# Cross attention with the values as the stationary operand and the probabilities scaled ahead of the product

## The edit

The values (128 x 64 of one head) become the stationary operand, and the turned probabilities (256 columns) stream. The two heads of a pair u are written to partitions 0 to 63 and 64 to 127 of one bank, so the heads come out turned, and `turn_heads` and the column of ones are gone. The row sums now come from the accumulating output of the exponential on ScalarE; VectorE inverts them, and GpSimd multiplies the probabilities by the inverse before they are turned. Scores run three steps ahead instead of two, with four probability buffers instead of three. Heads are split into high and low parts pair by pair in the loop, and much of the output projection moves into the loop.

```diff
         @block.gpsimd
-            pool.memset(va[:, :, :, XD], 1.0).then_inc(s["ones_set"], 1)
...
+            def normalise(n):
+                pool.wait_ge(s["sums_inverted"], n + 1)
+                pool.tensor_tensor(pp[:, n % PB], pp[:, n % PB], rc[:, n % PB].unsqueeze(2).to_broadcast([P, QT, S]),
+                                   ALU.mult).then_inc(s["probs_normalised"], 1)
...
         @block.tensor
             def turn(n):
-                pe.wait_ge(s["probs_exp"], 2 * (n + 1))
+                pe.wait_ge(s["probs_normalised"], n + 1)
...
-            def values(n):
-                u, hp = n // 2, n % 2
+            def values(u):
                 j, b = u // 2, u % 2
-                pe.wait_ge(PT[n % 2], n // 2 + 1)
-                if hp == 0 and u >= 2:
-                    pe.wait_ge(s["heads_normalised"], u - 1)
-                for qt in range(QT):
-                    for kt in range(QT):
-                        at = (hp * QT + qt) * VW
-                        ins = pe.matmul(O2[u % 2][:, at:at + VW], pt[:, n % 2, kt * S + qt * P:kt * S + (qt + 1) * P],
-                                        va[:, b * QT + kt, 2 * j + hp, :], start=kt == 0, stop=kt == QT - 1)
+                for hp in range(2):
+                    pe.wait_ge(PT[hp], u + 1)
+                if u >= 2:
+                    pe.wait_ge(s["heads_low"], u - 1)
+                for kt in range(QT):
+                    for hp, rows in enumerate(own_rows):
+                        ins = pe.matmul(O2[u % 2][rows, 0:S], va[:, b * QT + kt, 2 * j + hp, :],
+                                        pt[:, hp, kt * S:(kt + 1) * S], start=kt == 0, stop=kt == QT - 1)
                 ins.then_inc(s["values_ready"], 1)
-            def turn_heads(i):
...
+            def project_out(b, k):
+                pe.wait_ge(s["heads_low"], 2 * k + b + 1)
...
+                for i, t in enumerate(range(b * QT, (b + 1) * QT)):
+                    ins = split_matmul(pe, RB[t], [heads(part, k)[:, t * P:(t + 1) * P] for part in range(2)],
+                                       [w[:, k, :] for w in W["wo"]], k == i == 0, k == ET - 1 and i == QT - 1)
...
+            for n in range(AHEAD):          # AHEAD, PB = 3, 4
+                scores(n)
             for n in range(NHD + 1):
-                if n + 2 < NHD:
-                    scores(n + 2)
+                if n + AHEAD < NHD:
+                    scores(n + AHEAD)
                 if n < NHD:
                     turn(n)
                 if next_projection(n):
                     project(*next_projection(n))
-                if n >= 1:
-                    values(n - 1)
...
+                if n == NHD:
+                    project_out(1, 4)
+                    project_out(1, 5)
+                if n >= 2 and n % 2 == 0:
+                    values(n // 2 - 1)
+                if 23 <= n < 30:
+                    project_out(0, n - 23)
+                if NHD - 2 <= n < NHD:
+                    project_out(1, 2 * (n - NHD + 2))
+                    project_out(1, 2 * (n - NHD + 2) + 1)
+            project_out(1, 6)
+            project_out(0, 7)
+            project_out(1, 7)
...
         @block.scalar
+            for n in range(NHD + AHEAD + 1):
+                if n >= AHEAD and n - AHEAD < NHD and (n - AHEAD) % 2 == 0:
+                    place_probs(n - AHEAD)
+                if n < NHD:
+                    for qt in range(QT):
+                        act.wait_ge(s["scores_masked"], 2 * n + qt + 1)
+                        act.activation(pp[:, n % PB, qt, :], pp[:, n % PB, qt, :], ACT.Exp, bias=nm[:, n % PB, qt:qt + 1],
+                                       scale=-1.0, accum_out=sums[:, n % PB, qt:qt + 1]).then_inc(s["probs_exp"], 1)
...
+                if n >= 5 and n % 2:
+                    high((n - 5) // 2)
...
         @block.vector
+            def invert(n):
+                dve.wait_ge(s["probs_exp"], 2 * (n + 1))
+                dve.reciprocal(rc[:, n % PB], sums[:, n % PB]).then_inc(s["sums_inverted"], 1)
-            def normalise(u):
-                j, b = u // 2, u % 2
...
-            def low(i):
+            def low(u):
+                j, b = u // 2, u % 2
+                dve.wait_ge(s["heads_high"], u + 1)
+                part_low(dve, heads(1, j)[:, b * S:(b + 1) * S], O2[u % 2][:, 0:S],
+                         heads(0, j)[:, b * S:(b + 1) * S]).then_inc(s["heads_low"], 1)
```

More of the change, by code:

```diff
@@ L33 @@
 ET = XI // P
-VW = XD + 1
 AH, AKV, AD = 16, 4, 16
@@ L785, in stage_cross @@
         qst, kst = sb("qst", [P, 2, 2, GN], FR), sb("kst", [P, 2, 2, GN], FR)
-        ql, kh, kl = sb("ql", [P, GN], FR), sb("kh", [P, GN], FR), sb("kl", [P, 2, GN], FR)
+        ql, kh, kl = sb("ql", [P, GN], FR), sb("kh", [P, GN], FR), sb("kl", [P, GN], FR)
         klst = KL
-        va = sb("va", [P, GT, XH, VW])
-        pp = sb("pp", [P, 3, QT, S])
-        nm = sb("nm", [P, 4, QT])
+        va = sb("va", [P, GT, XH, XD])
+        AHEAD, PB = 3, 4
+        pp = sb("pp", [P, PB, QT, S])
+        nm, sums, rc = sb("nm", [P, PB, QT]), sb("sums", [P, PB, QT]), sb("rc", [P, PB, QT])
         pt = sb("pt", [P, 2, 2 * S])
-        rc = sb("rc", [P, 2, QT, 2])
-        ot = sb("ot", [P, GT, XI])
+        first_heads = sb("first_heads", [P, 2, ET // 2, GN], FR)
         PJ, S3, T2, O2 = ps[0], ps[1:4], ps[4:6], ps[6:8]
@@ L799, in stage_cross @@
         NV = GT * 2
-        EARLY = (NHD - 6, NHD - 4, NHD - 2, NHD)
-        TB = (PJ, PJ, PJ, PJ, T2[0], T2[1], PJ, T2[0])
-        RB = (*S3, O2[0])
+        RB = [bank[:, i * D:(i + 1) * D] for bank in (PJ, S3[2]) for i in range(QT)]
         SIZE = {n: W[n][0].shape[1] * W[n][0].shape[2] for n in LATE}
@@ L807, in stage_cross, with heads @@
         block = own.enter_context(nc.Block())
-        def heads(part, t):
-            x = ((eh, el)[part][:, t * 4 * P:(t + 1) * 4 * P] if t < 2 else K[("uh", "ul")[part]][:, t - 2, :])
-            return x.rearrange("p (k n) -> p k n", k=4)
+        def heads(part, j):
+            if j < ET // 2:
+                return first_heads[:, part, j, :]
+            if j < ET // 2 + KD:
+                return (eh, el)[part][:, (j - ET // 2) * GN:(j - ET // 2 + 1) * GN]
+            return K[("uh", "ul")[part]][:, j - ET // 2 - KD, :]
         def bank_of(j, which):
@@ L822, in next_projection @@
         def next_projection(n):
-            if n % 4 == 1 and n // 4 + 2 < ET:
+            if n % 4 == 0 and n // 4 + 2 < ET:
                 return n // 4 + 2, 0
-            if n % 4 == 3 and n // 4 + 3 < ET:
+            if n % 4 == 2 and n // 4 + 3 < ET:
                 return n // 4 + 3, 1
@@ L853, in _ @@
                         sp.dma_start(klst[j % 2][rows, hp, :].bitcast(F32),
-                                     kl[own_rows[hp], j % 2, :].bitcast(F32)).then_inc(ML[j % 2], 16)
+                                     kl[own_rows[hp], :].bitcast(F32)).then_inc(ML[j % 2], 16)
                 sp.wait_ge(s["q_low"], j + 1)
@@ L861, in _ @@
         def _(pool):
-            pool.memset(va[:, :, :, XD], 1.0).then_inc(s["ones_set"], 1)
[L863 to L866, removed]
+            def normalise(n):
+                pool.wait_ge(s["sums_inverted"], n + 1)
+                pool.tensor_tensor(pp[:, n % PB], pp[:, n % PB], rc[:, n % PB].unsqueeze(2).to_broadcast([P, QT, S]),
+                                   ALU.mult).then_inc(s["probs_normalised"], 1)
+            for n in range(NHD):
+                normalise(n)
+                if n % 4 == 3 and n // 4 < len(SPLIT):
+                    i = n // 4
+                    name, k = SPLIT[i]
+                    pool.wait_ge(w["cross_high"], i + 1)
+                    pool.tensor_tensor(piece_of(W[name][1], name, k, SIZE[name]), piece_of(RAWS[name], name, k, SIZE[name]),
+                                       piece_of(W[name][0], name, k, SIZE[name]).bitcast(F32),
+                                       ALU.subtract).then_inc(w["cross_low"], 1)
         @block.tensor
@@ L914, in turn @@
                         ins = pe.transpose(T2[n % 2][:, kt * S + qt * P:kt * S + (qt + 1) * P],
-                                           pp[:, n % 3, qt, kt * P:(kt + 1) * P], ident)
+                                           pp[:, n % PB, qt, kt * P:(kt + 1) * P], ident)
                 ins.then_inc(s["probs_turned"], 1)
-            def values(n):
-                u, hp = n // 2, n % 2
+            def values(u):
                 j, b = u // 2, u % 2
-                pe.wait_ge(PT[n % 2], n // 2 + 1)
-                if hp == 0 and u >= 2:
-                    pe.wait_ge(s["heads_normalised"], u - 1)
-                for qt in range(QT):
-                    for kt in range(QT):
-                        at = (hp * QT + qt) * VW
-                        ins = pe.matmul(O2[u % 2][:, at:at + VW], pt[:, n % 2, kt * S + qt * P:kt * S + (qt + 1) * P],
-                                        va[:, b * QT + kt, 2 * j + hp, :], start=kt == 0, stop=kt == QT - 1)
```

(112 more changed lines are left out.)

## The program it belongs to

```python
# x: 8 sequences of 256 tokens, 256 features; 16 heads of 64
def _L0_xattn_ref(q, k, v, attn_mask, Wq, Wk, Wv, Wo, num_heads):
    def proj_heads(x, W):
        y = jnp.einsum('bsd,ed->bse', x, W)
        return y.reshape(b, s, num_heads, -1).transpose(0, 2, 1, 3)
    qh, kh, vh = proj_heads(q, Wq), proj_heads(k, Wk), proj_heads(v, Wv)
    scores = jnp.einsum('bhqd,bhkd->bhqk', qh, kh) + attn_mask
    probs = jax.nn.softmax(scores, axis=-1)
    ctx = jnp.einsum('bhqk,bhkd->bhqd', probs, vh)
    ctx = ctx.transpose(0, 2, 1, 3).reshape(b, s, -1)
    return jnp.einsum('bse,de->bsd', ctx, Wo)
...
x = x + _L0_xattn_ref(_layernorm(x), ctx_1024, ctx_1024, mask, Wq, Wk, Wv, Wo, 16)
```

## Baseline

| | us |
|---|---|
| median of 3 runs | 1363.24 (1362.51 to 1365.64) |
| span of the profiled execution | 1366.9 |
| PE (TensorE) busy, whole span | 1235.4 (90%) |
| DVE (VectorE) busy | 919.3 (67%) |
| ACT (ScalarE) busy | 667.5 (49%) |
| POOL (GpSimd) busy | 307.2 (22%) |
| value product of the cross attention (L927), PE busy | 130.5 |
| its weight loads (L927), PEld busy | 130.0 |
| exponentials of the cross attention (L1051), ACT busy | 116.0 |

### Profiler output for the unedited kernel

How to read it: one execution, slowest core, us unless ns; L and a number is a source line. 1 busy time by engine, 2 the same in 40 slices (tenths; PEclk the granted TensorE clock), 3 DMA queues, 4 the chain that set the end, 5 groups by cost and what they waited for, 6 DMA issues and landing times. The chain is left out here.

```text
span 1366.9 us, 25049 instructions
## 1 busy us (share of the span) xinstructions
PE 1235.4 (90%) x8314; PEld 1094.1 (80%) x8314; DVE 919.3 (67%) x2895; ACT 667.5 (49%) x1471; POOL 307.2 (22%) x345
## 2 busy tenths in 40 slices
PE   5879998989999899889998989999896489999997
PEld 4669988957899797679988957899796468888886
DVE  6767767767576787567767766576776875555554
ACT  4636626663565475536627652565474322333232
POOL 2201005140000431300005140000430183333332
PEclk9999999999999999999999999999998589999999
DMA  6025400010551001025400010651701002222221
GB/s 254 1 64 134 112 17 1 1 63 1 128 137 46 17 1 63 1 63 135 113 17 1 2 62 1 140 132 40 292 1 35 9 15 40 40 39 34 38 39 24
DMA packets 45658, 80.35 MB, mean 59 GB/s; under 512 B 8448, under 2 KB 18176, under 8 KB 45024
## 3 DMA queue, kind: packets, MB, share of 16 engines
q1 hardware_dynamic: 37376, 69.19, 18.7%
q0 software_dynamic: 6720, 9.18, 4.1%
q10 hardware_dynamic: 1440, 0.39, 0.1%
HBM read 28.01 MB, written 8.78 MB: 27 GB/s over the span
## 5 line engine op out<-in xcount | busy, mean ns | idle before, releaser
L1051 ACT ACTIVATE b_pp<-b_pp,b_nm 128x256 f32<-128x256 f32 x256 | 116.0, 501 | 70.8 <-DVE b_nm L1089 69.9
L927 PEld LDWEIGHTS bank<-b_va,b_pt 128*128 128x128 f32 x1024 | 130.0, 194 | 4.6
L927 PE MATMUL bank<-b_va,b_pt 128*128 128x65 f32 x1024 | 130.5, 272 | 0.0
L1386 PE MATMUL bank<-c_v,c_pt 128*128 128x68 f32 x768 | 102.2, 269 | 4.2 <-DVE c_pt L1622 3.7
L1386 PEld LDWEIGHTS bank<-c_v,c_pt 128*128 128x128 f32 x768 | 97.2, 191 | 8.0 <-DVE c_pt L1622 7.2
L100 PE MATMUL bank<-e_up_low,e_xh 128*128 x210 | 90.6, 432 | 7.6 <-DVE e_xl L208 6.1
L1089 DVE CUSTOM_DVE_ANT_0 b_pp<-bank,mask 128x256 f32<-128x256 f32 x256 | 97.0, 418 | 0.0
L1924 ACT ACTIVATE e_th<-bank 128x512 f32<-128x512 f32 x35 | 21.0, 601 | 153.8 <-PE bank L102 153.8
L1810 POOL DMA_INDIRECT out<-e_ys,e_ids x35 | 56.4, 1612 | 146.4 <-DVE e_ys L2053 146.3
L1364 PE MATMUL bank<-c_kv,c_qv 128*128 128x128 f32 (+1 forms) x512 | 89.2, 298 | 0.0
L1289 POOL TENSOR_SCALAR c_qv<-c_rot,const 128x512 fp32r<-128x512 f32 x48 | 74.3, 1566 | 64.4 <-ACT c_rot L1502 64.4
(11 more groups left out here) (404 smaller groups left out, 3647.1 us busy)
## 6 DMA issues: line engine op xcount, KB each, us to landing
b_kst<-b_kh SPq DMA_DIRECT2D x128, 128.0 KB, 2.3
k_low_twice<-b_kl SPq DMA_DIRECT2D x128, 128.0 KB, 2.4
b_qst<-b_ql SPq DMA_DIRECT2D x64, 128.0 KB, 2.3
raw_up<-in_w SPq DMA_DIRECT2D x4, 768.0 KB, 10.1
raw_down<-in_w SPq DMA_DIRECT2D x4, 768.0 KB, 12.0
XN<-in_x SPq DMA_DIRECT2D x5, 512.0 KB, 3.3
context<-in_ctxT SPq DMA_DIRECT2D x4, 512.0 KB, 5.3
mask<-in_mask SPq DMA_DIRECT2D x4, 512.0 KB, 5.9
```

What stands on the lines that cost most here:

```text
L927: ins = pe.matmul(O2[u % 2][:, at:at + VW], pt[:, n % 2, kt * S + qt * P:kt * S + (qt + 1) * P], va[:, b * QT + kt, 2 * j + hp, :], start= ...
L1051: act.activation(pp[:, n % 3, qt, :], pp[:, n % 3, qt, :], ACT.Exp, bias=nm[:, n % 4, qt:qt + 1], scale=-1.0).then_inc(s["probs_exp"], 1)
L1386: ins = pe.matmul(OB[u % 2][:, at:at + AKV * AVW], pt[:, n % 4, i * P:(i + 1) * P], v[:, b * QT + kt].rearrange("p a b -> p (a b)"), start ...
```

## Expected

The prediction took ScalarE to bound the cross attention loop, at 45 to 47 us per 50: some 5 us saved a group, plus net 2 us behind the loop, four groups about 28 us: 1335 us, 8 in 10 between 1302 and 1367.

## Timing with the edit

Run time went up by 5.7%.

The kernel became slower: a median of 1441.37 us (1439.68 to 1442.44, 4 runs) beside 1362.88 us, a ratio of 1.0572 with the 95% interval [1.0553, 1.059]. The forecast was 1335 us.

A forecast was written before the change was run, and what follows sets the result against it.

The forecast's parts named there:

- ScalarE thus becomes the limit, at 45 to 47 us with its waits: Cross attention loop, per 50 us before: ScalarE's busy time 32.4 + 7.6 + 4 = 44, with waits 45 to 47.
- each read of an accumulator: ScalarE, after each exponential in the loop: 190 ns, 40 times, 7.6 us per 20 heads.
- the 21.0 us that the value product was busy: TensorE in the loop: 21.0 of 50 us replaced by about 11, so TensorE falls to some 40, at worst 46.
- The value product itself: TensorE in the loop: 80 passes of 256 columns for ten pairs, expected to take about 11 us.
- The end of each group: Behind the loop: half the output projection moves forward, head transposes go, last head's chain grows; net 2 us saved a group.
- some 5 were forecast: Cross attention loop: 3 to 5 us saved per 50, some 5 us a group.
- the 28 of the forecast: Whole kernel: four groups together save about 28 us, giving 1335 us.
- The danger that was named: Loop steps wait on ScalarE, VectorE, GpSimd and back: 0.3 us net loss per step, 128 steps, near 1385 us; slower 0.22.
- GpSimd's multiply: GpSimd in the loop: 20 times about 1.3 us, 26 us per 20 heads.
- halves of the array that take turns: TensorE's value product: 17 us per ten pairs if the halves take turns, 8.5 us if side by side.

## Review

### Why the prediction was wrong

**The main cause.** The change closed a ring of waits between three in-order queues, and that ring sets the loop of the cross attention. TensorE makes each projection in one PSUM bank; ScalarE copies its high part out of the bank and VectorE its low part (the take-out), and only then can the next projection start. With the scores running three steps ahead, ScalarE and VectorE reach the take-out three and four steps after TensorE made the projection, instead of one and two. There it stands behind a copy of probabilities that waits for the value product; the value product stands behind the projection in TensorE's order; and the next projection waits for the take-out. At its fastest a block of four heads took 12.5 us by the timeline, against 10 us before, when TensorE was busy all the time. With the take-outs moved one step earlier and nothing else changed, the kernel took 1353.1 us instead of 1441.4, and its ratio to the kernel before was 0.9929 [0.9903, 0.9955]; the second group's loop fell from 94.6 to 70.6 us with the same 442 matmul instructions. With the rest of the order as it is, the whole loss of 5.7%, and a little more, hangs on that place in two queues.

By the order in the two kernels, two further changes lie on the same ring; the diff shown above has the first. Before, the value product that the copy of probabilities needs stood ahead of their turn in TensorE's order, and by the trace the copy waited only for the turn (2.1 us in 50 us of the loop); now the two heads of a pair are multiplied together, behind the turn and the projection of the same step, so the copy waits for all three. And the projections were moved from the odd to the even steps of TensorE, which puts take-out and copy into the same step of ScalarE, where before they took turns. Moving the take-outs one step earlier makes them take turns again. What each of these two does alone was not run, so their shares are not shown.

**The step that failed: "ScalarE thus becomes the limit, at 45 to 47 us with its waits".** For the 20 heads that took 50 us before, the prediction added up busy times for each engine, took the largest and allowed 1 to 3 us for waits. But no sum was the limit: at 12.5 us for four heads, 20 heads take 62.6 us, and in the second group's loop TensorE is busy for 74.0 of 94.6 us, ScalarE for 52.7 and VectorE for 52.4. In that loop ScalarE waits 37.1 us for the value product and TensorE 16.3 us for the bank of the projections. The prediction put this wait at nothing: it did not follow the bank through the three queues.

**Two of its sums were wrong as well, in opposite directions.** The prediction charged ScalarE 190 ns for each read of an accumulator, 7.6 us of its 44. The read starts before the exponential has ended, so the next exponential starts 0.50 us after the one before it (437.63, then 438.13), against 0.45 us before (18.6 us for 41 exponentials): it costs 0.05 us and not 0.19. For TensorE it took the 21.0 us that the value product was busy from the 50 us, put 11 in their place and came to 40. But matmuls of neighbouring groups overlap: in those 50 us the busy times of TensorE's groups add up to 78.6 us. From the first pass of a head's value product to the first of the scores behind it are 0.81 us (403.46 to 404.27), so 20 heads held TensorE for 16.2 us. With the take-outs one step earlier, TensorE is busy for all 8.89 us of a block, 44.5 us for 20 heads, and ScalarE for 7.58, 37.9 us for 20 heads. TensorE stays the limit.

**What was right, and what was luck.** The value product itself came out as forecast: its eight passes and the first of the scores behind them start within 1.01 us a pair (435.95 to 436.96), where 1.1 were reckoned; measured the same way, two heads took 1.62 us before. The end of each group gained 2.0 us (17.2 to 15.2), as forecast. With the take-outs one step earlier the second group's loop took 70.6 us instead of 74.9, 4.3 us less where some 5 were forecast; that these agree is luck, since the forecast came from ScalarE at 45 to 47 us and TensorE set the pace at 44.5. By the medians this kernel gains 8.7 us on the one before, not the 28 of the forecast.

**The danger that was named was the wrong one.** The prediction saw a slower end, 1385 us, by each head's chain through the reciprocal and GpSimd's multiply in queues that run in order, and by halves of the array that take turns. (Its figure does not add up: 0.3 us on each of 128 steps are 38 us, which gives 1402.) TensorE's turn waited 1.4 us for that multiply in the whole second loop, and with the multiply left out the kernel took 1444.5 us, no less than with it. The multiply takes 1.04 us a head (1.3 were reckoned), and the look-ahead of three steps leaves room for it. The halves did not take turns. That the queues run in order did matter, but for the bank of the projections and not for the chain of a head.

**The clock is not the main cause, but it adds to the loss.** The granted clock of the second loop fell to 0.89, from 0.98 before (a mean over stretches at 2.4 GHz and at 1.2 GHz, in a loop in which TensorE now has gaps). The block of 12.5 us, from 431.5 to 444.1 us, ran at a granted clock of 1.00, with matmuls of 512 columns at 0.39 us, the duration that they have before; in a stretch at the lower level (427.9 to 430.2 us) they last 0.63 us. Four blocks in a row (388.2 to 442.9 us), at a mean granted clock of 0.91, took 54.7 us, where four of 12.5 us are 50.1. And with the value product put ahead of the projection, a stretch of 50 us at a granted clock of 1.00 still took 11.5 us a block.

**What stays open.** With the earlier take-outs the four groups took 103.2, 99.9, 99.9 and 100.0 us from the turned input to the last residual addition, 22 us less together than the 106.3 us of each before, but the profiled span fell by only 15.6 us, and the medians by 8.7. Some 7 us of the spans went into the stages outside; the profile of the kernel before is also of one of its longer executions (a span of 1366.9 us, where later ones had 1358.4 to 1364.5). This was not followed up. The change also keeps one buffer instead of two for the low part of the keys. VectorE waited for the transfer out of it once in the second loop, 2.8 us, and twice with the earlier take-outs, 4.0 us, so it does not explain the loss; what a second buffer would give back was not run.

### What to carry to other kernels

Where several engines run their own orders in a loop, follow each shared buffer round once: who frees it, what stands before the freeing in that queue, and what that waits for. A look-ahead that is raised for one chain (here the scores) must not carry along a take-out that another chain waits for; and when the look-ahead grows, the place of each take-out has to be chosen again together with the producer's order: here two changes of order that gave back 88 and 44 us alone gave back 5 us together. The busy time of the busiest engine bounds such a loop from below only; if no engine comes near its full share in the trace, look for the ring. And price a piece of TensorE's work by the distance from its first start to the first start behind it, not by the busy time of its group, which overlaps with its neighbours.

### What the runs showed of the hardware that was not expected

The halves of the array work side by side with f32 operands. On the whole array, at a granted clock of 1.00, passes of 512 f32 columns start 0.43 us apart (a stretch of the Mamba stage before: 44.90, 45.33, 45.76), so one of 256 columns would hold it for 0.21 us, and eight, one after the other, for 1.7. The eight passes of a pair's value product, 256 columns on half the array each, start two by two, at 435.95, 436.22, 436.43 and 436.65, and the scores behind them at 436.96: 1.01 us together.

```profile
44.39 1.96 PE L493 MATMUL bank<-a_av,const 128*128 128x512 f32 x4
...
435.95 1.08 PE L935 MATMUL bank<-b_pt,b_va 128*64 128x256 f32 x8
436.96 0.38 PE L909 MATMUL bank<-k_low_twice,b_qst 128*128 128x256 f32 x1
```

The Trainium skill, page "TensorEngine Tiling (Array Packing)", section "Key Properties", says that different tiles can load weights and multiply in parallel and that a change of the tiling mode drains TensorE. The trace agrees that they multiply in parallel. Of a drain it shows what would fit one: the weight loads stand still for 0.36 us before the first one for the halves and for 0.38 us before the first one behind them. The price is small: the step from the last matmul of a projection to the first of the halves is 0.32 us (435.63 to 435.95), against 0.23 us between two matmuls of the projection.

ScalarE's read of an accumulator lasts 190 ns and delays the next exponential by only 0.05 us. GpSimd's multiply of 128x512 f32 values by a broadcast factor took 1.04 us, and a low part that VectorE made while it ran (433.63 to 434.32, in the multiply from 433.39 to 434.43) took 0.69 us, as in the kernel before. Of the 256 masked additions on VectorE only 5 ran wholly beside it, so their unchanged time (418 ns before, 420 after) shows nothing on this.
